# Folding the last layer's weights in the expert stage, with a pass through DRAM, and GpSimd's roots one step later in the attention

## The edit

The folding of W2 moves from the attention to the experts. There SyncE loads W2 into a new buffer after the weights of the second tile, GpSimd folds one piece after each gather from the seventh on, and SyncE stores the folded weights to an internal DRAM tensor after the last tile's result and waits for that. The attention stage loads the folded weights from there. Separately, in the attention GpSimd's roots for the input norm (now "roots") and for the norm of the results ("tail") come one step later in its program; VectorE's variances stay where they were.

```diff
@@ -912,6 +912,9 @@
         xT_ps, x_ready, u_ps, tanh_ready, h_ready = sem("xT_ps"), sem("x_ready"), sem("u_ps"), sem("tanh_ready"), sem("h_ready")
         o_ps = sem("o_ps")
         y_ready, stored = sem("y_ready"), [sem("stored0"), sem("stored1")]
+        fold_a, fold_b = sb("fold_a", P, KF, D), sb("fold_b", P, KF, D)
+        fold_loaded, folded, fold_stored = sem("fold_loaded"), sem("folded"), sem("fold_stored")
+        FOLDS = [(m, x, sub) for m in range(3) for x in range(KF >> (m + 1)) for sub in range(2)]
         PAIRS = (TILES - 1) // 2
         assert TILES == 2 * PAIRS + 1
         block = ctx.enter_context(nc.Block())
@@ -946,6 +949,7 @@
                 sp.dma_start(g.slot_out[bass.ds(t * P, P), :], y_tok[:, b, :]).then_inc(stored[b], 16)
             load(0, 0, True)
             load(1, 1, True)
+            sp.dma_start(fold_a[:], g.dram["ffn_w2"]).then_inc(fold_loaded, 16)
             load(2, 0)
             with sp.Fori(0, PAIRS - 1) as m:
                 for b in range(2):
@@ -954,6 +958,9 @@
             store(TILES - 3, 0)
             store(TILES - 2, 1)
             store(TILES - 1, 0)
+            sp.wait_ge(folded, len(FOLDS))
+            sp.dma_start(g.ffn_folded, fold_b[:]).then_inc(fold_stored, 16)
+            sp.wait_ge(fold_stored, 16)
             for b in range(2):
                 sp.wait_ge(stored[b], 16 * ((TILES + 1 - b) // 2) + 16)
 
@@ -971,12 +978,26 @@
                 .then_inc(here_ready, 1)
             pool.wait_ge(slots_ready, 1)
 
+            def fold(n):
+                m, x, sub = FOLDS[n]
+                if n == 0:
+                    pool.wait_ge(fold_loaded, 16)
+                if x == 0 and sub == 0 and m:
+                    pool.wait_ge(folded, n)
+                src, dst = (fold_a, fold_b) if m % 2 == 0 else (fold_b, fold_a)
+                h = 1 << m
+                a = src[:].rearrange("p (n two h) d -> p n two h d", two=2, h=h)
+                o = dst[:].rearrange("p (n two h) d -> p n two h d", two=2, h=h)
+                p.tensor_tensor(o[:, x, sub], a[:, x, 0], a[:, x, 1], ALU.subtract if sub else ALU.add).then_inc(folded, 1)
+
             for t in range(TILES + 1):
                 if t >= 2:
                     pool.wait_ge(xT_ps, t - 1)
                 p.indirect_dma_start(x_tok[:, t % 2, :], None, g.xm_rows,
                                      bass.IndirectOffsetOnAxis(ap=slot_token[:, t % TILES:t % TILES + 1], axis=0))\
                     .then_inc(x_loaded[t % 2], 16)
+                if 6 <= t < 6 + len(FOLDS):
+                    fold(t - 6)
 
         @block.tensor
         def _(pe):
@@ -1586,13 +1607,11 @@
         CONSTS = 7
         block = ctx.enter_context(nc.Block())
 
-        when = {"norm": {2: 0, 3: 5}, "apply": {2: 1, 3: 7}, "turn": {2: 2, 3: 9}, "g": {2: 3, 3: 10}, "logs": {2: 4, 3: 11},
+        when = {"norm": {2: 0, 3: 5}, "roots": {2: 1, 3: 6}, "apply": {2: 1, 3: 7}, "turn": {2: 2, 3: 9}, "g": {2: 3, 3: 10}, "logs": {2: 4, 3: 11},
                 "gates": {2: 5, 3: 12}, "sums": {2: 6, 3: 14}, "distances": {1: 0, 2: 8, 3: 16},
                 "spread": {1: 1, 2: 9, 3: 17}, "k_ends": {1: 2, 2: 10, 3: 18}, "q_ends": {1: 3, 2: 11, 3: 19},
                 "v": {1: 1, 2: 11, 3: 19}, "k": {1: 4, 2: 12, 3: 20}, "q": {1: 5, 2: 13, 3: 21},
                 "turn_k": {1: 6, 2: 14, 3: 22}, "states": {1: 7, 2: 15, 3: 23}}
-        FOLDS = [(m, x, sub) for m in range(3) for x in range(KF >> (m + 1)) for sub in range(2)]
-        FOLD_FROM = 4
 
         def stage(u, name, run_stage):
             for x, at in when[name].items():
@@ -1613,8 +1632,9 @@
                 sp.dma_start(w[m][:], g.dram["gla_w" + m]).then_inc(loaded, 16)
             sp.dma_start(gamma[:], g.dram["gla_gamma"]).then_inc(loaded, 16)
             sp.dma_start(beta[:], g.dram["gla_beta"]).then_inc(loaded, 16)
-            for m in ("w2", "had", "w1", "w3"):
-                sp.dma_start(g.ffn[m], g.dram["ffn_" + m]).then_inc(g.ffn_w2_loaded if m == "w2" else g.ffn_loaded, 16)
+            sp.dma_start(g.ffn["w2b"], g.ffn_folded).then_inc(g.ffn_loaded, 16)
+            for m in ("had", "w1", "w3"):
+                sp.dma_start(g.ffn[m], g.dram["ffn_" + m]).then_inc(g.ffn_loaded, 16)
 
         @block.gpsimd
         def _(pool):
@@ -1641,18 +1661,6 @@
                 pool.wait_ge(n_rstd_ready, 2 * x + 1)
                 p.tensor_tensor(n_bias[:], n_neg[:], n_rstd[:], ALU.mult).then_inc(n_rstd_ready, 1)
 
-            def fold(n):
-                m, x, sub = FOLDS[n]
-                if n == 0:
-                    pool.wait_ge(g.ffn_w2_loaded, 16)
-                if x == 0 and sub == 0 and m:
-                    pool.wait_ge(g.folded, n)
-                src, dst = (g.ffn["w2"], g.ffn["w2b"]) if m % 2 == 0 else (g.ffn["w2b"], g.ffn["w2"])
-                h = 1 << m
-                a = src.rearrange("p (n two h) d -> p n two h d", two=2, h=h)
-                o = dst.rearrange("p (n two h) d -> p n two h d", two=2, h=h)
-                p.tensor_tensor(o[:, x, sub], a[:, x, 0], a[:, x, 1], ALU.subtract if sub else ALU.add).then_inc(g.folded, 1)
-
             def spread_q(u):
                 x, j, k = u // UNITS, u % UNITS // KD, u % KD
                 pool.wait_ge(q_used, x * KD + (k + 1))
@@ -1679,12 +1687,10 @@
             def step(u):
                 if u + 1 < LAST:
                     spread_q(u + 1)
-                if 0 <= u - FOLD_FROM < len(FOLDS):
-                    fold(u - FOLD_FROM)
-                n = pair_at(u, PAIR + 2)
+                n = pair_at(u, PAIR + 3)
                 if n is not None:
                     tail(n)
-                stage(u, "norm", norm)
+                stage(u, "roots", norm)
             steps(step)
 
         @block.tensor
@@ -2226,8 +2232,7 @@
         @block.tensor
         def _(pe):
 
-            pe.wait_ge(g.ffn_loaded, 16 * 3)
-            pe.wait_ge(g.folded, 2 * (KF - 1))
+            pe.wait_ge(g.ffn_loaded, 16 * 4)
             for f in range(KF):
                 if f >= 2:
                     pe.wait_ge(g.w2h_ready, f - 1)
@@ -2462,6 +2467,7 @@
         g.xm_rows = nc.dram_tensor("xm_rows", (SEQS * P, D), F32, kind="Internal").ap()
         g.slot_out = nc.dram_tensor("slot_out", (TILES * P, D), F32, kind="Internal").ap()
         g.w2_loaded = g.sem("w2_loaded")
+        g.ffn_folded = nc.dram_tensor("ffn_folded", (P, KF, D), F32, kind="Internal").ap()
         g.ident, g.upto, g.after, g.ones = sb("ident", P, P), sb("upto", P, P), sb("after", P, P), sb("ones", P, P)
         g.neg_half = sb("neg_half", P, SEQS)
         g.x_loaded, g.a_exp = g.sem("x_loaded"), g.sem("a_exp")
@@ -2477,8 +2483,7 @@
         g.ffn.update({m: g.moe_w2[:, n].rearrange("p a b -> p (a b)").rearrange("p (k f) -> p k f", k=KD)
                       for n, m in ((3, "w1"), (4, "w3"))})
         g.ffn["had"] = g.moe_w2[:, 5, 0, 0:P]
-        g.ffn_w2_loaded, g.ffn_loaded = g.sem("ffn_w2_loaded"), g.sem("ffn_loaded")
-        g.folded, g.w2h_ready = g.sem("folded"), g.sem("w2h_ready")
+        g.ffn_loaded, g.w2h_ready = g.sem("ffn_loaded"), g.sem("w2h_ready")
         gla_phase(nc, g)
         channel_phase(nc, g)
         ffn_phase(nc, g)
```

## The program it belongs to

```python
# experts, first layer: two of eight for each token
h = silu(jnp.einsum('td,efd->tef', xf, w1))
eo = jnp.einsum('tef,edf->ted', h, w2)
out = jnp.einsum('ted,te->td', eo, combine)

# gated linear attention, second layer: 16 heads of 16
def step(S, inp):
    qt, kt, vt, gt = inp
    S = S * jnp.exp(gt)[..., None] + kt[..., None] * vt[..., None, :]
    yt = jnp.einsum('bhk,bhkv->bhv', qt, S)
    return (S, yt)
o = _layernorm(y, gamma, beta) @ Wo.T

# feed-forward, second layer
hidden = jax.nn.silu(x @ W1.T) * (x @ W3.T)
hidden = fwht(hidden)          # over the 1,024 hidden features
out = jnp.einsum('bsh,dh->bsd', hidden, W2)

# the second layer in the decoder
x = x + attn(_layernorm(x))
x = x + xattn(_layernorm(x), ctx_2048, ctx_2048)
x = x + ffn(_layernorm(x))
```

## Where the time went without the edit

| what | value |
|---|---|
| time, median of 3 runs | 1284.14 us (1283.02 to 1289.72) |
| the profiled execution, its own time | 1285.25 us |
| its span in the trace | 1283.5 us |
| TensorE (PE) busy | 1078.4 us, 84% |
| VectorE (DVE) busy | 628.0 us, 49% |
| ScalarE (ACT) busy | 378.2 us, 29% |
| GpSimd (POOL) busy | 301.2 us, 23% |
| moved from and to DRAM | 75.49 MB read, 9.31 MB written |

### Its profile

One profiled execution on the slowest core, in us unless ns is written; L12 is line 12 of the kernel. 1 busy time (PEld: TensorE's weight loads), 2 busy tenths in 40 slices (PEclk: granted clock), 3 DMA queues, 4 the chain that ended last, 5 costly groups with the idle time before them and its releaser, 6 DMA issues. The chain is left out here.

```text
span 1283.5 us, 17798 instructions
## 1 busy us (share of the span) xinstructions
PE 1078.4 (84%) x6284; PEld 775.7 (60%) x6285; DVE 628.0 (49%) x1364; ACT 378.2 (29%) x801; POOL 301.2 (23%) x354
## 2 busy tenths in 40 slices
PE   3798998946999999993179899768987967799998
PEld 2355655536999999992135555455765745465565
DVE  4775757443222222223887744365565638534422
ACT  2545545311222222220033313453433223211110
POOL 3113133321111111102544300233664500000000
PEclk9898989957999999997579999778788888899999
DMA  6000000044555545443111000300000011000000
GB/s 218 1 1 17 1 17 10 8 180 156 194 174 181 186 168 200 163 163 127 49 50 35 14 1 1 142 1 2 2 1 2 2 66 66 1 1 16 16 17 17
DMA packets 30600, 85.53 MB, mean 67 GB/s; under 512 B 5329, under 2 KB 18642, under 8 KB 23762
## 3 DMA queue, kind: packets, MB, share of 16 engines
q1 hardware_dynamic: 27090, 75.37, 16.7%
q0 software_dynamic: 3456, 9.44, 2.1%
HBM read 75.49 MB, written 9.31 MB: 66 GB/s over the span
## 5 line engine op out<-in xcount | busy, mean ns | idle before, releaser
L1015 PEld LDWEIGHTS e_bank_u<-e_x_feat,e_w 128*128 128x128 f32 x1248 | 146.8, 193 | 4.3 <-issue 1.3
L1015 PE MATMUL e_bank_u<-e_x_feat,e_w 128*128 128x128 f32 x1248 | 147.3, 277 | 1.8 <-ACT e_x_feat L1039 1.8
L1026 PE MATMUL e_bank_o<-moe_w,e_h_feat 128*128 x624 | 141.2, 379 | 0.6 <-DVE e_y_tok L1118 0.6
L1026 PEld LDWEIGHTS e_bank_o<-moe_w,e_h_feat 128*128 128x128 f32 x624 | 115.5, 190 | 15.1 <-issue 1.0
L1110 DVE SCALAR_TENSOR_TENSOR e_h_feat<-e_tanh,e_bank_u 128x512 f32<-128x512 f32 x78 | 53.6, 687 | 127.9 <-ACT e_tanh L1047 127.9
L1047 ACT ACTIVATE e_tanh<-e_bank_u 128x512 f32<-128x512 f32 x78 | 46.6, 597 | 213.0 <-PE e_bank_u L1015 213.0
L977 POOL DMA_INDIRECT e_x_tok<-xm_rows,e_slot_token x40 | 38.1, 951 | 241.2 <-PE e_bank_x L1004 233.6
L1661 POOL TENSOR_TENSOR g_qbd<-g_q_feat,g_head 128x1024 f32<-128x1024 f32 x32 | 64.8, 2034 | 46.3 <-PE g_bank_s L1784 26.0
L311 PE MATMUL bank_a<-h_feat,win 128*128 128x512 f32 x144 | 69.9, 628 | 5.6 <-DVE gate L658 5.6
L1118 DVE COPY e_y_tok<-e_bank_o 128x256 f32<-128x256 f32 x39 | 16.6, 425 | 95.5 <-PE e_bank_o L1026 95.5
L2386 PE MATMUL f_bank_g<-f_n_feat,moe_w 128*128 128x512 f32 x128 | 62.0, 608 | 1.2 <-ACT f_n_feat L2406 1.2
(11 more groups left out here) (409 smaller groups left out, 1912.1 us busy)
## 6 DMA issues: line engine op xcount, KB each, us to landing
e_w<-in_moe_w SPq DMA_DIRECT2D x39, 1024.0 KB, 4.9
moe_w<-in_moe_w SPq DMA_DIRECT2D x8, 1024.0 KB, 9.1
slot_out<-e_y_tok SPq DMA_DIRECT2D x39, 128.0 KB, 1.9
moe_w<-in_ffn_w SPq DMA_DIRECT2D x3, 1024.0 KB, 9.2
xm_rows<-xm_tok SPq DMA_DIRECT2D x4, 512.0 KB, 3.0
k_v_feat<-in_ctx_feat SPq DMA_DIRECT2D x4, 512.0 KB, 4.3
s_w<-in_switch_w SPq DMA_DIRECT2D x2, 1024.0 KB
c_c_tok<-in_ctx SPq DMA_DIRECT2D x4, 512.0 KB, 4.1
```

The lines of the kernel that those rows point to most:

```text
L1015: last = nc.tensor.matmul(bank_u[b][n][:, f, :], w1[b][:, k, P * (HALF * n + f):P * (HALF * n + f + 1)], x_feat[:, b, k, :], start=(k == 0 ...
L1026: last = nc.tensor.matmul(bank_o[1 - b][:], h_feat[:, 1 - b, f, :], w2[:, bass.ds(e, 1), f, :].rearrange("p a d -> p (a d)"), start=(f == ...
```

## A guess before measuring

TensorE was taken to set the pace in the second layer's attention, mostly waiting for GpSimd's spread queries when idle; 17 us gained there less 4.5 in the experts gave about 12 us less, 1272 us, range 1264 to 1281.

## On the chip

New time over old: 0.9876, so faster.

The changed kernel took 1268.95 us (median of 4 runs, 1266.94 to 1273.13) against 1284.39 us for the kernel before on the same occasion: a ratio of 0.9876 with a 95% interval of 0.9846 to 0.9907, so 15.4 us less. The profiled execution took 1267.5 us.

What follows compares the result with a forecast made beforehand.

Steps and rivals of the forecast that it cites:

- TensorE waits for GpSimd's spread queries because they stand behind folds and roots: Second layer's attention: 13.8 us in five waits for g_qbd, queued in GpSimd's program order; the 6.34 us wait should vanish.
- The wait of 3.73 us shrinks to about 1, because g_kt comes only after the same variance: Attention, after the root of the next group's norm: TensorE's 3.73 us wait falls to about 1, as VectorE's g_kt remains.
- Some 10 us less waiting and 7 us from the clock, 17 in all: Attention: some 10 us from five waits, 7 us from half-speed matmuls behind them (0.88 us per group of scores); about 17.
- Each spread query goes ahead of the root at no cost: Attention, GpSimd's order: each spread query goes ahead of the root; no cost was put on this in the sum.
- The store at the end of the experts costs 3.5 us, all exposed: End of experts: storing 1,024 KB of folded weights behind the last result adds some 3.5 us, all of it exposed.
- The additional load delays an early tile by 1 us: Experts: an additional load of 1,024 KB between the second and third expert weights may delay an early tile by 1 us.
- The predicted 12 us less: Whole kernel: 17 us gained in the attention less 4.5 us paid in the experts, about 12 us.

## Looking back

### Why the prediction was right, and which of its steps was wrong

The main cause of the 15.4 us (1284.39 to 1268.95 us) lies in the second layer's attention, which shrank from 182.9 to 164.4 us between the first and the last unit's scores. Two parts made it. The folds of W2 no longer read on-chip memory while VectorE prepares the keys of a new group: that took a wait of 6.34 us before one unit's scores down to 0.83 us and kept TensorE's clock up behind it. And the spread queries no longer stand behind a root that waits for its variance. With the roots alone moved the kernel took 1278.36 us against 1285.84 (ratio 0.9958), with the folds alone moved 1276.14 us against the same (0.9939).

**TensorE waits for GpSimd's spread queries because they stand behind folds and roots.** Half right. It holds for four of the five waits, 7.4 us in all: there the unit's own spread query ended 0.05 us before the scores. It is wrong for the largest, 6.34 us. That unit's spread query had been ready for 5.15 us; VectorE's keys, g_kt, ended last, 0.1 us before the scores. The profile named GpSimd as the releaser, and the prediction took its word instead of counting which spread query belongs to which unit: the fold of 2.48 us that it names stands behind this unit's spread query, not ahead of it. VectorE's operations from g_dist to g_kt took 12.4 us in the kernel before and 6.0 us after. Two runs with the roots moved as in the change tell the causes apart. With the folds still in the attention but in pieces of 256 elements, the kernel took 1276.47 us (ratio 0.9931) and the wait was 2.94 us, although the spread query was ready; with the last four folds replaced by writes of about the same length, which read nothing, it took 1270.88 us (ratio 0.9879) and the wait was 0.56 us. As the folds leave the attention on either reading, the wait had to shrink whichever was right; that this term came out is in part luck. The Trainium skill, page "SBUF — State Buffer", section "Who interferes with whom", states this rule: "A DVE instruction with two SBUF inputs contends with a GpSimd instruction that reads SBUF, not with one that only writes it". The traces agree: g_dist took 2.78 us beside a fold and 1.21 us beside a write. The small g_neg_end, a tensor_scalar with one input, was held up too (1.89 us instead of 0.24); the Trainium skill, in the same section, counts tensor_scalar among the operations that can contend with GpSimd, under conditions on their operands.

**The wait of 3.73 us shrinks to about 1, because g_kt comes only after the same variance.** Right: 0.76 us is left, and g_kt ended 0.1 us before the scores. The waits of 0.64, 0.73 and 2.32 us went altogether.

**Some 10 us less waiting and 7 us from the clock, 17 in all.** The sum was near (18.5 measured), but its terms were mis-sized in opposite ways, and that they made up for each other is luck. The five waits themselves gave 12.2 us (13.8 to 1.6, of which 0.8 us each is left before the eighth and the nineteenth unit's scores). But TensorE's idle time fell by 7.2 us only, as other waits came up: 1.7 us more before the second unit's scores, 2.0 us for g_kt before the ninth's and 1.2 us more before the transposes of the results. Its matmuls took 11.2 us less (158.7 to 147.4), at a mean granted clock of 0.88 instead of 0.83. In the 11.9 us behind the longest wait the clock was 0.65 before; the same two steps take 8.2 us at 1.00 after. The Trainium skill, page "TensorE: Matmul & The Clock Gate", section "What's actually happening", names two levels of this clock, 1.2 and 2.4 GHz. The traces agree: the sixteen score matmuls took 1.97 us at a granted clock of 0.50 and 1.09 us at 1.00.

**Each spread query goes ahead of the root at no cost.** This was assumed and missed. The third spread query now starts at 848.66 us, beside VectorE's scan for the next group (two inputs on chip), which takes 4.02 us instead of 2.29. The second unit's scores, which wait for the g_kt behind that scan, came 1.7 us later, with the change and with the roots alone alike.

**The store at the end of the experts costs 3.5 us, all exposed.** Right in kind; it measured 2.9 us from the last result's copy to the addition of the results (20.4 us against 17.5). The two rows behind the estimate, a load of the same size at 4.9 us and a small store at 1.9, differ by 3.0 us, and no row stood for the half microsecond on top of that; the store landed in 4.0 us. With the store put before the last two results that stretch was 17.45 us again.

**The additional load delays an early tile by 1 us.** It did not: from the first tile's up-projection to the last result's copy it took 286.4 us after and 286.5 before. The load took 10.3 us behind the weights of two tiles, and the third tile's weights, issued 11 us after it, weren't late. GpSimd's folds fitted beside the gathers, and VectorE's operations there kept their 0.69 us, as predicted.

The predicted 12 us less came from 17 less 4.5; by the profile the attention and the store together gave 18.5 less 2.9, which is 15.6 and close to the 15.4 measured. In the profiled executions another 2.9 us lie ahead of the experts, where nothing was changed; that is between two executions and no effect.

The pass through DRAM was not needed for the gain. With all folds in the attention, only four of them moved from steps 14 to 17 to steps 18 to 21, and the roots one step later, the kernel took 1269.28 us (ratio 0.987, interval 0.9815 to 0.9926), no more than with the change (1268.95 us, 0.9876).

### What to carry to other kernels

Where an instruction waits for two producers, count the instances and see whose output for this very instance ended last; a releaser in the profile can be the engine that merely ended something later. An engine off the critical path can cost as much by what it reads beside another engine as by what it delays in its own order, so move such work to steps in which the other engine has nothing urgent. And count a wait on TensorE with the slow matmuls that follow it: here they were worth more (11.2 us) than the idle time (7.2 us).

### What the runs showed of the hardware

- VectorE and GpSimd hold each other up instruction by instruction when both read on-chip memory. An operation of 1,024 elements a partition (g_dist) took 1.21 us alone and beside a write of zeros, and 2.78 to 2.84 us beside folds. One of 8 elements (g_neg_end) took 0.16 us alone, 0.24 us beside a write, and up to 2.32 us beside a fold or a spread query.
- It goes both ways: GpSimd's root of 2 elements a partition took 0.70 us with no such operation beside it, 1.1 us beside g_kt of 0.69 us, and 2.6 us beside the scan of 2.29 us.
- The same work can take 2.8 us less by the granted clock alone: one unit's step (into scores 14) took 12.7 to 12.9 us in some executions and 9.9 in others. Behind the same wait of 2.30 us its eight matmuls ran 3.78 us at a granted clock of 0.50 in the one case and 1.99 us at 1.00 in the other.
